# Third layer norm taken per token tile, filler products in three waits for norms, and the split of the normalised rows placed behind the splits of tokens and first weights

## The diff under test

The third norm works on tile 0 as soon as tile 0's last output products are done, and then on tile 1. TensorE runs products whose results nobody reads (`fill`) ahead of the second norm's transposes, ahead of the third's, and between the tiles of the third. On ScalarE the split `fN_hi` moves behind the token split and the first weight split; on VectorE `fN_lo` moves behind the top 2 and ahead of the second weight split. The clearing of the gate weights covers only the columns that no transfer fills.

```diff
@@ ScalarE
-            layernorm_sd(2)
+            for t in range(NT):
+                act.wait_ge(ln_var_ready[2], t + 1)
+                nc.scalar.activation(ln_sd[:, t:t + 1], ln_var[:, t:t + 1], ACT.Sqrt).then_inc(ln_sd_ready[2], 1)
             layernorm_drain(2, 1.0, fT)
-            act.wait_ge(ln_h_ready[2], NT)
-            nc.scalar.activation(fN_s[0], fN, ACT.Copy).then_inc(fN_hi_done, 1)
             act.wait_ge(lnT_act[2], NT)
             act.wait_ge(lnT_dve[2], NT)
...
             act.sem_inc(gelu_done, 1)
             half(0, 0)
+            act.wait_ge(ln_h_ready[2], NT)
+            nc.scalar.activation(fN_s[0], fN, ACT.Copy).then_inc(fN_hi_done, 1)
             act.wait_ge(gate_ps, 1)
             nc.scalar.activation(logT, ps[0:E, 4, 0:TOK], ACT.Copy).then_inc(logT_ready, 1)
             half(0, 1)
@@ VectorE
-            dve.wait_ge(wout_used, H)
-            for t in range(NT):
+            def residual(t):
                 for a in range(2):
                     xs = x_sb[:, t, a * HALF:(a + 1) * HALF]
-                    last = nc.vector.tensor_tensor(xs, xs, ps[:, 2 * t + a, :], ALU.add)
-                    last.then_inc(x2_ready, 1)
-            dve.wait_ge(x2_ready, NT * 2)
+                    nc.vector.tensor_tensor(xs, xs, ps[:, 2 * t + a, :], ALU.add).then_inc(x2_ready, 1)
+
+            def tile_stats(t):
+                dve.wait_ge(x2_ready, 2 * t + 2)
+                for a in range(2):
+                    last = nc.vector.bn_stats(ln_st[:, t, a, :], x_sb[:, t, a * HALF:(a + 1) * HALF])
+                link(last)
+                link(nc.vector.bn_aggr(ln_mv[:, t, :], ln_st[:, t, :, :].rearrange("p a s -> p (a s)")))
+                nc.vector.tensor_scalar(ln_var[:, t:t + 1], ln_mv[:, t, 1:2], EPS, None, ALU.add).then_inc(ln_var_ready[2], 1)
+
+            def tile_normal(t):
+                dve.wait_ge(ln_sd_ready[2], t + 1)
+                link(nc.vector.reciprocal(ln_rs[:, t:t + 1], ln_sd[:, t:t + 1]))
+                nc.vector.tensor_scalar(fN[:, t, :], x_sb[:, t, :], ln_mv[:, t, 0:1], ln_rs[:, t:t + 1],
+                                        ALU.subtract, ALU.mult).then_inc(ln_h_ready[2], 1)
+
+            dve.wait_ge(wout_tile, 1)
+            residual(0)
+            tile_stats(0)
+            dve.wait_ge(wout_used, H)
+            residual(1)
+            nc.vector.memset(gate_swd[:, :, E:AR], 0.0).then_inc(gate_zeroed, 1)
+            tile_normal(0)
+            tile_stats(1)
+            tile_normal(1)
...
-            nc.vector.memset(gate_swd, 0.0).then_inc(gate_zeroed, 1)
-            layernorm(2, fN)
...
             layernorm_drain(2, 1.0, fT)
-            dve.wait_ge(fN_hi_done, 1)
-            nc.vector.tensor_tensor(fN_s[1], fN, fN_s[0].bitcast(F32), ALU.subtract).then_inc(fN_lo_done, 1)
-            dve.wait_ge(norm_hi, NT)
-            for t in range(NT):
+            for t in range(NT):
+                dve.wait_ge(norm_hi, t + 1)
                 at = (slice(None), slice(None), slice(t * P, (t + 1) * P))
...
             link(nc.vector.tensor_scalar(far[:, :, :], flat, -1000.0, 1000.0, ALU.mult, ALU.add))
+            dve.wait_ge(fN_hi_done, 1)
+            nc.vector.tensor_tensor(fN_s[1], fN, fN_s[0].bitcast(F32), ALU.subtract).then_inc(fN_lo_done, 1)
             half(0, 1)
@@ TensorE
-            def layernorm_turn(n, hN=hN):
+            def fill(bank, count):
+
+                for _ in range(count):
+                    mm(ps[:, bank, 0:TOK], cst[:, 0:P], b1T[:, 0:TOK], start=True, stop=True)
+
+            def layernorm_turn(n, hN=hN, between=0):
                 for t in range(NT):
+                    if t > 0:
+                        fill(6, between)
                     pe.wait_ge(ln_h_ready[n], t + 1)
...
+            fill(4, 17)
             layernorm_turn(1)
...
                 for t in range(NT):
+                    if g == H - 1 and t == 1:
+                        last.then_inc(wout_tile, 1)
                     for part, wpart in ((0, 0), (1, 0), (0, 1)):
...
-            layernorm_turn(2, fN)
+            fill(6, 6)
+            layernorm_turn(2, fN, 3)
```

More of the change, by code:

```diff
@@ L285, in build @@
         wout_hi_done, wout_lo_done = sem("wout_hi_done"), sem("wout_lo_done")
-        wout_used = sem("wout_used")
+        wout_used, wout_tile = sem("wout_used"), sem("wout_tile")
         x2_ready = sem("x2_ready")
```

## What the kernel has to compute

```python
x = x + xattn(layernorm(x), ctx, mask)          # 25088 masked memory tokens
x = x + attn(layernorm(x), Wqa, Wqb, Wkva, Wkvb, Wout)   # 16 heads, causal, 256 tokens
x = x + moe(layernorm(x), ...)                  # the third norm feeds this

def moe(x):                                     # 256 tokens x 1024, E=8, K=2, cap=40
    top_p, top_i = top_k(softmax(x @ gate_w), K)
    for k in range(K):                          # rows are gathered per expert by position
        buf[e, pos] = x                         # kept where pos < cap
        h = gelu(buf @ w1 + b1); y = h @ w2 + b2
        y = y + gelu(buf @ wd) @ wu
        out += y[e, pos] * weight
    sh = gelu(x @ sw1 + sb1) @ sw2 + sb2 + gelu(x @ swd) @ swu
    return out + 0.2 * sh
```

## Where the time went without the edit

| what | value |
|---|---|
| median of three runs | 1267.3 us |
| profiled execution, its time and its span | 1265.09 us, 1262.4 us |
| TensorE matmul busy | 1209.0 us (96%) |
| VectorE busy | 907.2 us (72%) |
| ScalarE busy | 764.1 us (61%) |
| chain that ended last, by engine | PE 82%; DVE 10%; issue 5%; ACT 3%; DMA 1% |

### One profiled run, no edit

How to read it: one execution, slowest core, us unless ns; L and a number is a source line. 1 busy time by engine, 2 the same in 40 slices (tenths; PEclk the granted TensorE clock), 3 DMA queues, 4 the chain that set the end, 5 groups by cost and what they waited for, 6 DMA issues and landing times.

```text
span 1262.4 us, 16258 instructions
## 1 busy us (share of the span) xinstructions
PE 1209.0 (96%) x5826; PEld 842.9 (67%) x5826; DVE 907.2 (72%) x890; ACT 764.1 (61%) x874; POOL 0.2 (0%) x4
## 2 busy tenths in 40 slices
PE   4997999978999999999999999999999999999998
PEld 3446577757666866776677668666866776677665
DVE  4213244466898698769886986888698869877983
ACT  1100333334877578667867774877577667857781
POOL 0000000000000000000000000000000000000000
PEclk9998999989999999999999999999999999999997
DMA  7506000052899799979997998899699979997970
GB/s 265 224 1 267 1 1 1 31 184 83 307 346 381 245 326 366 364 248 333 361 341 271 343 366 297 300 324 390 252 336 358 355 254 339 359 348 268 347 297 33
DMA packets 141450, 331.81 MB, mean 263 GB/s; under 512 B 15722, under 2 KB 34493, under 8 KB 140654
## 3 DMA queue, kind: packets, MB, share of 16 engines
q1 hardware_dynamic: 141422, 331.44, 73.7%
HBM read 330.36 MB, written 1.05 MB: 263 GB/s over the span
## 4 chain that ended last, share of the span: by engine, by line
PE 82%; DVE 10%; issue 5%; ACT 3%; DMA 1%; SPq 0%; DVEq 0%; ACTq 0%
PE ps L1180 15%; PE ps L1173 15%; PE ps L1184 8%; PE ps L1175 7%; PE ps L1205 7%; PE ps L1190 7%; DVE w_lo L792 5%; PE ps L1106 4%; PE ps L1000 2%; PE ps L971 2%; ACT w_hi L508 2%; PE ps L1078 1%; PE ps L1213 1%; DVE x_sb L785 1%; PE ps L1046 1%
## 5 line engine op out<-in xcount | busy, mean ns | idle before, releaser
L792 DVE TENSOR_TENSOR w_lo<-raw,w_hi 128x2048 fp32r<-128x2048 f32 x288 | 654.6, 2289 | 154.0 <-ACT w_hi L508 153.0
L508 ACT ACTIVATE w_hi<-raw 128x2048 fp32r<-128x2048 f32 x288 | 551.6, 1918 | 133.1 <-PE ps L1205 59.9
L1173 PE MATMUL ps<-w_hi,xs_hi 128*80 128x512 f32 x512 | 202.6, 396 | 4.5 <-DVE w_lo L792 4.5
L1173 PE MATMUL ps<-w_hi,xs_lo 128*80 128x512 f32 x512 | 200.7, 392 | 0.0
L1180 PE MATMUL ps<-w_hi,hid_hi 128*80 128x512 f32 x512 | 162.6, 399 | 0.0
L1180 PE MATMUL ps<-w_hi,hid_lo 128*80 128x512 f32 x512 | 159.8, 393 | 0.0
L1184 PE MATMUL ps<-w_lo,hid_hi 128*80 128x512 f32 x512 | 138.9, 393 | 0.0
L1175 PE MATMUL ps<-w_lo,xs_hi 128*80 128x512 f32 x512 | 138.3, 391 | 0.0
L1173 PEld LDWEIGHTS ps<-w_hi,xs_hi 128*80 128x80 f32 x512 | 75.6, 148 | 51.5 <-DVE w_lo L792 8.6
L1184 PEld LDWEIGHTS ps<-w_lo,hid_hi 128*80 128x80 f32 x512 | 75.7, 148 | 42.5
L1180 PEld LDWEIGHTS ps<-w_hi,hid_lo 128*80 128x80 f32 x512 | 75.7, 148 | 42.5
(11 more groups left out here) (232 smaller groups left out, 1217.8 us busy)
## 6 DMA issues: line engine op xcount, KB each, us to landing
raw<-in_L_ffn_w_dram SPq DMA_DIRECT2D x256, 1024.0 KB, 5.9
raw<-in_L_ffn_sw_dram SPq DMA_DIRECT2D x32, 1024.0 KB, 9.1
ring<-in_L_attn_Wout_dram SPq DMA_DIRECT2D x4, 2048.0 KB, 15.0
ring<-in_ctx_dram SPq DMA_DIRECT2D x2, 2048.0 KB, 9.2
ring<-in_L_attn_Wkvb_dram SPq DMA_DIRECT2D x1, 4096.0 KB, 24.1
ring<-in_L_attn_Wqb_dram SPq DMA_DIRECT2D x1, 3072.0 KB, 17.3
late<-in_L_ffn_wu_dram SPq DMA_DIRECT2D x24, 128.0 KB
arena<-in_L_attn_Wkva_dram SPq DMA_DIRECT2D x1, 1280.0 KB, 16.2
```

The costliest lines, as they stand in the source:

```text
L508: nc.scalar.activation(w_s[0][:, n % SPLIT, :], raw[:, n % RAW, :], ACT.Copy).then_inc(w_hi_done, 1)
L792: nc.vector.tensor_tensor(w_s[1][:, n % SPLIT, :], raw[:, n % RAW, :], w_s[0][:, n % SPLIT, :].bitcast(F32), ALU.subtract).then_inc(w_lo_d ...
L1173: mm(to, xs_s[part][:, 4 * x + c, :], hi[:, c, :], start=(x == 0 and c == 0 and part == 0), stop=False)
```

## Timing with the edit

Change in run time: -0.24%.

The changed kernel took 1263.96 us in the median of 14 runs, against 1267.28 us for 14 runs of the kernel before: a ratio of 0.9976, with a 95% interval of 0.9968 to 0.9983, about 3.0 us faster by this ratio and 3.3 us between the medians. The forecast was 1267.1 us, as good as no change; the time lies 0.5 us above the low end of the stated range, 1263.5 to 1270.8.

A forecast was written before the change was run, and what follows sets the result against it. No single engine bounds it where the change acts, but a chain from attention output to gather, with a TensorE stream behind. Terms -1.8 + 0.6 + 1.0 = -0.2 us, taken as no change: 1267.1 us, range 1263.5 to 1270.8.

The forecast's parts named there:

- The second norm: Ahead of the second norm's transposes: filler gives full clock, halving their 3.67 us; the drain ends about 1.8 us earlier.
- The third norm's splits: Third norm: logits copy about 1.7 us earlier, but the 2.29 us rows remainder moves behind top 2; selection 0.6 us late.
- The idle time ahead of the gather: TensorE ahead of the gather: 5.8 us idle, not 2.7; low clock may cost some 2 us, at even odds 1 us.
- the late selection: Behind the second weight remainder, which begins at 295.1 us, not 294.54: selection and gather 0.6 us late.
- What lies behind the gather: Everything behind the gather, 77% of the time: a TensorE stream that only shifts with the chain ahead of it.

## Looking back

### Why the time came out 3 us lower than the forecast

The main cause of the measured gain is the filler ahead of the second norm's transposes. With it alone the kernel before took 1262.88 us, 3.4 us less (ratio 0.9973, interval 0.9964 to 0.9983); with everything else of the change and not this filler it took 1266.98 us (ratio 1.0003, interval 0.9994 to 1.0012). The work on the third norm brought nothing on balance, since its gain was given back by the new order of the splits.

- **The second norm.** The forecast was that the filler keeps the clock at full speed, that the 16 transposes then take half of 3.67 us, and that the stage ends 1.8 us earlier. The mechanism holds: the clock in that stretch rose from 0.52 to 1.00 and the transposes took 1.97 us. The step that failed is the size of this term, 3.4 us by the runs, and it failed because the trace of one execution was taken for the kernel. In that execution the clock had risen again just as the first projection began, which took 7.14 us. In a second profile of the same kernel the clock rose later and the projection took 8.90 us; in the changed kernel without the filler, 8.99 us. So without filler the stage, from the first residual add to VectorE's copy of the compressed rows behind the second projection, took 25.4, 27.2 and 27.3 us, and in five profiles with it 23.7. The filler removes not only the slow transposes but also whatever part of the next product would still run at half clock: 1.7 us in the execution that was read, about 3.5 us in the two others. The page "TensorE: Matmul & The Clock Gate" of the Trainium skill, in its Part 1 on the clock gate, says that the default state is throttled and that activity releases it, and that the number of slow products differs between runs of one kernel. The two profiles of the kernel before agree, with 7.14 and 8.90 us for one group of 32 products.

- **A hint that was there.** The profiled execution of the kernel before took 1265.09 us, when the median of the three runs was 1267.3. It was a quick one, and what it showed of the clock was the good case in the second norm and in the third, though not at the program's end. Of 32 later runs of that kernel ten took 1264.2 to 1265.0 us and the other 22 took 1265.9 to 1268.4 us. That these two groups are the two cases of the second norm is not shown.

- **The third norm's splits.** The forecast said that the logits copy would move by some 1.7 us but that the 2.29 us remainder of the rows, put behind the top 2, would more than use that up, so that the selection came 0.6 us late. The trace after shows 1.84 us and 0.35 us, or 2.0 and 0.2 counted from the end of the attention's output products: the direction, and the size within 0.4 us. The new order costs more than that, though, against what the rest of the change could have had. With the row split back in its old place the kernel took 1259.51 us, some 3.7 us less than the change as made: the split on ScalarE then fills a wait of about 2 us for the drains, and its remainder on VectorE is done before the wait for the softmax rather than after it. Against the filler of the second norm alone (ratio 0.9973), taking the third norm by tiles with its fillers in the old order brings 3.3 us (ratio 0.9947); the new order gives that back.

- **The idle time ahead of the gather.** The forecast put 5.8 us of idle time there in place of 2.7, and held it an even chance that the clock falls in it and some 2 us are lost. TensorE idled 5.92 us, the clock fell, and the gather, from VectorE's slot numbers to its last copy of gathered rows, took 13.2 us in place of 11.5. With products put into that gap the gather began at the same time, ran at full clock and took 11.5 us, and the kernel 1259.94 us. That shows the price of the slow gathers to be 1.7 us; why that kernel stands about 3.5 us under the change by the ratios remains open.

- **The sum.** The forecast added -1.8 us for the second norm, 0.6 us for the late selection and 1.0 us for the clock. Against the one profile it was read from, this came out: the second norm took 1.7 us less, and the stretch from there to the last copy of gathered rows 1.8 us more. That profile did not stand for the kernel. The timed runs say about -3.4 us for the first term and about 0.3 us, not told apart from zero, for the rest of the change. The rest came out smaller than forecast because the kernel before has bad cases of its own in the third norm: from the copy of the compressed rows to the last copy of gathered rows it took 188.2 us in its first profile and 189.8 in its second, where the first shared half began at half clock; the change took 190.0. So the time lies within the stated range by the range's width and not because the sum was right.

- **What lies behind the gather.** The forecast took all of it to shift only. In the profiles it also changed in length: 954.1 us in the first of the kernel before, 951.5 to 951.7 in six others, and 950.0 in the one with products ahead of the gather.

- **Fillers in the third norm.** Without them, in the old order, the gate product took 6.06 us in place of 3.64, yet the gather was only 0.3 us later in the profile, which is of the fastest of seven executions. The kernel took 1260.63 us in place of 1259.51, with overlapping intervals. Their own worth was not settled.

### What to carry to other kernels

Where TensorE waits some microseconds for another engine, the loss isn't only the slow instructions right behind the wait that one trace shows: here the half clock reached into the next long product by a different amount from execution to execution (7.14 or 8.90 us for the same products), so the stage should be read from several profiles, or at least from one whose time lies at the median. Discarded products in the wait bought 3.4 us here, with no edit on any other engine. And before work is moved off one place of an engine that keeps its program order, see whether it would stand in a wait there: here a split put behind a wait that it would have filled cost 3.7 us.

### What the runs showed of the hardware

- Stages in which nothing was changed differ between executions: from the start to the first residual add the eight profiles took 94.7 to 96.9 us. In the first profile of before, which took 94.7 us, the first group of four 128x512 products took 2.58 us; in the change without the second norm's filler, which took 96.9, it took 3.76 us. The groups right behind it took 1.88 us in both.
- The clock also falls near the end of the program while TensorE is busy. In the first profile of before, the granted clock was 0.50 from 1232 to 1238 us, a stretch that held the last products with 33 rows and the first shared products behind them, in which TensorE was busy throughout. From the first of those 33-row products to the end of the shared products it took 17.9 us there, 16.2 us in the profile of the change (clock 0.61 and 0.53 from 1234 to 1238 us), and 14.6 us in the profile of the change with products ahead of the gather, where the clock stayed at 1.00 through that part.
- TensorE's idle time of 2.7 us ahead of the gather left the clock at 1.00 in the first trace of before, that of 5.92 us after the change did not. The length of one wait does not settle it: in the second profile of before the first shared half began at half clock (products 0.21 us apart, where the first profile has 0.12) after a wait of 2.65 us, ahead of which lay a wait of 1.11 us and only two small products.
